# Layer entry in quarter pieces, fewer idle products, reordered output tails in a two-layer attention kernel

## The edit

The outputs of the 64 tail channels are multiplied, added and stored before those of the 128. The small products of "gt" alternate between the two column halves. The transposes to tokens, of both layers, fill one bank completely before the next. "bkl" becomes four uses to a half, each of 256 columns, with transposes, copies and subtractions by quarter. The idle products around layer 1's group sums go from 10 ahead and 10 behind to 4 ahead and 5 + 7 behind. The key `("bkl", 0, 0)` of KEEP_CLOCK stays, while the uses of that kind now have four parts.

```diff
-KEEP_CLOCK = {("gn", 0): 2, ("in", 0, 0): 4, ("bk", 0, 0): 9, ("gn", 1): 10, ("in2", 0, 0): 10,
+KEEP_CLOCK = {("gn", 0): 2, ("in", 0, 0): 4, ("bk", 0, 0): 9, ("gn", 1): 4, ("in2", 0, 0): 7,
               ("bkl", 0, 0): 5, ("proj", Q0, 0): 6, ("proj", VT, 0): 8}
+KEEP_BEHIND_SUMS = 5
...
-        ps.add(range(8), [("in2", hf, j) for hf in range(2) for j in range(2)] + [("bkl", 0, kt) for kt in range(2)]
-               + [("proj", *p) for p in PROJ_EARLY] + [("bkl", 1, kt) for kt in range(2)] + [("proj", *p) for p in PROJ_LATE])
+        ps.add(range(8), [("in2", hf, j) for hf in range(2) for j in range(2)] + [("bkl", 0, j, kt) for j in range(2) for kt in range(2)]
+               + [("proj", *p) for p in PROJ_EARLY] + [("bkl", 1, j, kt) for j in range(2) for kt in range(2)] + [("proj", *p) for p in PROJ_LATE])
...
-            for dst, src in ((y[0:C0, :], X0), (y[C0:C, :], X1)):
+            for dst, src in ((y[C0:C, :], X1), (y[0:C0, :], X0)):
...
+                if layer:
+                    idle = ps.claim(pe, ("in2", 0, 1))
+                    for _ in range(KEEP_BEHIND_SUMS):
+                        mm(idle[:, 0:128], ident, ident)
...
-                for blk in range(BLK):
-                    cols, at = slice(128 * blk, 128 * blk + 128), C * (blk % 2)
-                    pe.transpose(both[blk // 2][:, at:at + C0], src0[:, hf, cols], ident)
-                for blk in range(BLK):
-                    cols, at = slice(128 * blk, 128 * blk + 128), C * (blk % 2)
-                    last = pe.transpose(both[blk // 2][:, at + C0:at + C], src1[:, hf, cols], ident[0:C1, 0:C1])
-                    if blk % 2:
-                        last.then_inc(ps.filled((kind, hf, blk // 2)), 1)
+                for j in range(2):
+                    for blk in (2 * j, 2 * j + 1):
+                        cols, at = slice(128 * blk, 128 * blk + 128), C * (blk % 2)
+                        pe.transpose(both[j][:, at:at + C0], src0[:, hf, cols], ident)
+                    for blk in (2 * j, 2 * j + 1):
+                        cols, at = slice(128 * blk, 128 * blk + 128), C * (blk % 2)
+                        last = pe.transpose(both[j][:, at + C0:at + C], src1[:, hf, cols], ident[0:C1, 0:C1])
+                    last.then_inc(ps.filled((kind, hf, j)), 1)
...
+            def quarters_to_channels(hf):
+
+                for j in range(2):
+                    both = [claim(("bkl", hf, j, kt)) for kt in range(2)]
+                    ps.wait_taken(pe, ("in2", hf, j))
+                    for kt, (n, cols) in enumerate(((C0, slice(0, C0)), (C1, slice(C0, C)))):
+                        for b in range(2):
+                            last = pe.transpose(both[kt][0:n, 128 * b:128 * b + 128], hn[:, hf, 2 * j + b, cols], ident)
+                        last.then_inc(ps.filled(("bkl", hf, j, kt)), 1)
...
-                for own in (slice(0, 64), slice(64, 128)):
-                    mm(bank[own, C:2 * C], a0[:, C0:C], wps[:, 0, :], stop=False)
-                    last = mm(bank[own, C:2 * C], a1[:, C0:C], wps[:, 1, :], start=False)
+                for k, a in enumerate((a0, a1)):
+                    for own in (slice(0, 64), slice(64, 128)):
+                        last = mm(bank[own, C:2 * C], a[:, C0:C], wps[:, k, :], start=(k == 0), stop=(k == 1))
...
-            add(*tail_terms, lambda hf: ("lp", 1), stop=True)
+            ps.wait_taken(pe, ("lp", 1))
             add_tail(lambda hf: tail_w[:, hf, C0:C], tail_terms[1], stop=True).then_inc(ps.filled(("y", "tail")), 1)
+            add(*tail_terms, stop=True)
...
-                for kt, dst in enumerate((nch[:, HT * hf:HT * hf + HT], ncb[0:C1, HT * hf:HT * hf + HT])):
-                    copy(dst, ps.wait_full(act, ("bkl", hf, kt))[0:(C0, C1)[kt], :]).then_inc(nc_ready, 1)
+                for j in range(2):
+                    pix = slice(HT * hf + QT * j, HT * hf + QT * j + QT)
+                    for kt, dst in enumerate((nch[:, pix], ncb[0:C1, pix])):
+                        copy(dst, ps.wait_full(act, ("bkl", hf, j, kt))[0:(C0, C1)[kt], 0:QT]).then_inc(nc_ready, 1)
...
-                pix = slice(HT * hf, HT * hf + HT)
-                lower_parts("bkl", hf, (nch[:, pix], ncb[0:C1, pix]), (ncl[:, pix], ncb[C1:128, pix]), lambda kt: (nc_ready, 2 * hf + kt + 1))
+                for j in range(2):
+                    pix = slice(HT * hf + QT * j, HT * hf + QT * j + QT)
+                    for kt, (up, low) in enumerate(((nch[:, pix], ncl[:, pix]), (ncb[0:C1, pix], ncb[C1:128, pix]))):
+                        use = ("bkl", hf, j, kt)
+                        dve.wait_ge(nc_ready, 4 * hf + 2 * j + kt + 1)
+                        dve.tensor_tensor(low, ps.bank(use)[0:(C0, C1)[kt], 0:QT], up.bitcast(F32), ALU.subtract).then_inc(ps.freed(use), 1)
...
             for hf in HALVES:
+                pix = X1[:, HT * hf:HT * hf + HT]
+                dve.tensor_tensor(pix, ps.wait_full(dve, ("y", "tail"))[64 * hf:64 * hf + 64, :], pix, ALU.add).then_inc(y_ready, 1)
+            for hf in HALVES:
                 pix = X0[:, HT * hf:HT * hf + HT]
                 dve.tensor_tensor(pix, ps.wait_full(dve, ("y", hf))[:, :], pix, ALU.add).then_inc(y_ready, 1)
-            for hf in HALVES:
-                pix = X1[:, HT * hf:HT * hf + HT]
-                dve.tensor_tensor(pix, ps.wait_full(dve, ("y", "tail"))[64 * hf:64 * hf + 64, :], pix, ALU.add).then_inc(y_ready, 1)
```

More of the change, by code:

```diff
@@ L445, in swin_and_channel_attention @@
         HALVES = range(2)
+        QT = HT // 2
         SQUARES_AT, POOL_AT = 16, 13
@@ L810, in project @@
                 bank = claim(use)
-                for kt in range(2):
-                    ps.wait_taken(pe, ("bkl", hf, kt))
+                for j in range(2):
+                    for kt in range(2):
+                        ps.wait_taken(pe, ("bkl", hf, j, kt))
                 pix = slice(HT * hf, HT * hf + HT)
@@ L940, in _ @@
             for hf, tiles_due in enumerate((PROJ_EARLY, PROJ_LATE)):
-                to_channels("bkl", hf, hn, lambda j: ps.wait_taken(pe, ("in2", hf, j)))
+                quarters_to_channels(hf)
                 for due in tiles_due:
```

## The program it belongs to

```python
# x: (8, 192, 32, 32); per core one image, 192 channels x 1024 pixels
x = x + L0(_gn(x), ...)   # layernorm, 8x8 shifted-window attention, projection, layernorm, GELU MLP
x = x + L1(_gn(x), ...)   # the layer that most of the change is in:
    xn  = (x - mu) / sqrt(var + 1e-5) * ln_w + ln_b          # over channels
    qkv = dwconv(einsum('bchw,oc->bohw', xn, w_qkv), w_dw)   # 3x3 depthwise
    attn = relu(einsum('bhcn,bhdn->bhcd', qn, kn) * temperature)   # channel attention, 24x24 a head
    LP  = relu(resized pooled v);  HP = depthwise 3x3 / 5x5 / 7x7 of v
    out = Ch ** -0.5 * einsum('bhcd,bhdn->bhcn', attn, v) + qn * HP + LP
    out = einsum('bchw,oc->bohw', out, w_proj)
# _gn: group norm over 32 groups of 6 channels, without weights
```

## Where the time went without the edit

| | |
|---|---|
| measured, three runs | 187.26 us median (186.04 to 187.34) |
| profiled execution | 187.42 us |
| its span, slowest core | 185.6 us (cores 183.8 to 185.6) |
| TensorE busy | 168.8 us (91%) |
| VectorE busy | 141.7 us (76%) |
| ScalarE busy | 100.1 us (54%) |
| GpSimd busy | 78.0 us (42%) |
| granted TensorE clock, mean of a core | 0.981 to 0.989 |

### Its profile

The page is one execution under the profiler, slowest core; times in us unless marked ns, Lnnn a source line. Parts: engine busy times, 40 slices in busy tenths (PEclk is TensorE's granted clock), DMA queues, the critical chain, the costliest instruction groups (busy, mean ns, idle before and its releaser), DMA issues. The chain is left out here.

```text
span 185.6 us, 3788 instructions; the slowest of 8 cores (183.8 to 185.6 us)
## 1 busy us (share of the span) xinstructions
PE 168.8 (91%) x1430; PEld 126.6 (68%) x1430; DVE 141.7 (76%) x329; ACT 100.1 (54%) x209; POOL 78.0 (42%) x141
## 2 busy tenths in 40 slices
PE   0199999999999999999999959999999999999991
PEld 0199997789889998887799748786346833385320
DVE  0636964399997889788882773999999989999423
ACT  0059356618775769344000386268999993965300
POOL 8110499940611212002601360000999999994000
PEclk9999996999999999999999999999999999999999
DMA  5999300000000000000000000002024910000005
GB/s 153 253 307 316 88 5 0 2 4 4 4 0 4 0 4 0 0 2 0 0 4 0 0 0 4 0 0 68 5 59 112 206 32 4 2 0 0 0 0 170
DMA packets 2627, 8.38 MB, mean 45 GB/s; under 512 B 393, under 2 KB 542, under 8 KB 2610
## 3 DMA queue, kind: packets, MB, share of 16 engines
q1 hardware_dynamic: 2610, 8.15, 16.3%
HBM read 5.17 MB, written 0.79 MB: 32 GB/s over the span
## 5 line engine op out<-in xcount | busy, mean ns | idle before, releaser
L592 PE MATMUL bank<-first_constants 128*128 128x128 f32 x108 | 17.3, 322 | 8.5 <-DMA first_constants<-in_first 8.5
L592 PEld LDWEIGHTS bank<-first_constants 128*128 128x128 f32 x108 | 15.8, 230 | 8.7 <-DMA first_constants<-in_first 8.5
L522 POOL TENSOR_TENSOR rs<-ve,neg_half 128x2 f32<-128x2 f32 x12 | 8.5, 706 | 26.0 <-DVE ve L1293 25.6
L573 POOL TENSOR_TENSOR image<-image,h 128x512 f32<-128x512 f32 x8 | 10.0, 1273 | 19.9 <-ACT h L1164 19.8
L1511 DVE SCALAR_TENSOR_TENSOR bank<-vt_padded,first_constants,bank 128x512 f32<-128x512 f32 x22 | 14.8, 746 | 0.0
L1086 ACT ACTIVATE hid<-bank,bias 128x512 f32<-128x512 f32 x12 | 8.1, 684 | 8.3 <-PE bank L592 8.2
L1489 DVE SCALAR_TENSOR_TENSOR image<-raw,first_constants,image 128x512 f32<-128x512 f32 x16 | 10.9, 745 | 0.1
L1004 ACT ACTIVATE h<-X,gnb,grs 128x512 f32<-128x512 f32 x2 | 1.5, 807 | 15.9 <-POOL gnb L515 15.9
L573 POOL TENSOR_TENSOR image<-image,hp 128x512 f32<-128x512 f32 x8 | 10.0, 1273 | 0.0
L583 POOL TENSOR_TENSOR hp_tail<-hp_tail,h 128x512 f32<-128x512 f32 x7 | 9.2, 1314 | 0.7
L592 PE MATMUL bank<-both,w1s 128*128 128x512 f32 x24 | 9.3, 390 | 0.0
(11 more groups left out here) (272 smaller groups left out, 522.4 us busy)
## 6 DMA issues: line engine op xcount, KB each, us to landing
late_constants<-in_late SPq DMA_DIRECT2D x1, 996.0 KB
w_in<-in_w SPq DMA_DIRECT2D x1, 768.0 KB, 10.8
wqkv_in<-in_wqkv SPq DMA_DIRECT2D x1, 704.0 KB, 9.1
wl_in<-in_wl SPq DMA_DIRECT2D x1, 640.0 KB, 13.8
v_edges<-v_padded SPq DMA_DIRECT2D x2, 315.0 KB, 5.4
v_edges<-v_padded SPq DMA_DIRECT2D x2, 288.0 KB, 3.7
X<-in_x SPq DMA_DIRECT2D x1, 512.0 KB, 4.8
out_y<-X SPq DMA_DIRECT2D x2, 256.0 KB, 2.1
```

The source lines that it names most:

```text
L522: chain.done(gp.tensor_tensor(rs[:, h, own], ve[:, h, own], neg_half[:, own], ALU.pow))
L573: gp.tensor_tensor(dst, dst, image(products[n % RING]), ALU.add).then_inc(taps_kq, 1)
L592: return pe.matmul(dst, lhsT, rhs, start=start, stop=stop, skip_group_check=True)
```

## Measured

Change in run time: +1.2%.

| | before | after |
|---|---|---|
| median | 187.3 us (186.04 to 187.35) | 189.65 us (188.6 to 189.92) |
| ratio, 95% interval | | 1.0124 (1.0087 to 1.0162) |
| spans of the cores, profiled execution | 183.8 to 185.6 us | 184.7 to 188.1 us |
| granted TensorE clock, mean of a core | 0.981 to 0.989 | 0.973 to 0.991 |

A forecast was written before the change was run, and what follows sets the result against it. VectorE was taken to bound the last third. Gains of 1.9 (entry), 0.4 and 0.4 us (end) less 0.4 (middle) gave 2.3 us, or 185.0; 0.4 added for the clock's fall gave 185.4 us, range 183.9 to 187.2.

The forecast's parts named there:

- the chance of that fall: Layer 1's entry: granted clock falls where five idle products vanish, 2.5 us longer, 187.5 us; somewhat less likely than not, 0.4 added.
- The entry's gain: Layer 1's entry, up to its first projection: earlier group sums, bank filling and smaller pieces together gain 1.9 us.
- Sums earlier: Layer 1's entry: with four idle products ahead, not ten, the group sums start at about 98.4 us, 1.1 us gained.
- banks one by one: Layer 1's entry: filling banks one by one brings the token statistics forward by about 0.25 us.
- pieces of 256 columns: Layer 1's entry: the subtraction, cut in 256-column pieces, overlaps the copies, about 0.6 us gained.
- The loss in the middle: Value-tail filters wait for the copy of the last projection's bank, about 0.9 us on TensorE, partly absorbed; 0.4 charged.
- limit of the last third: Last third of the kernel: VectorE hardly waits from first to last tap, so bringing layer 1's first projection forward counts.
- the reordered end: End of the kernel: paired half-width products and earlier tail additions gain 0.4 us each.
- the additions: End: tails' sums added while TensorE works, one 0.69 us addition follows, not two; less the larger last store, 0.4 us gained.
- alternating small products of the weighing: Weighing at the end: eight half-width products run in pairs on the two column halves, 0.4 us gained.

## Afterwards

### Why the prediction was wrong

The forecast was 185.4 us, faster by 1%; the time was 189.65 us, slower by 1.2%.

**The main cause.** The change renames the uses of a bank, and a table that asks for five idle products ahead of one of them keeps the old name. These products vanish, TensorE stands idle for 1.48 us there, and on six of the eight cores the granted clock falls to 0.50 behind it, 1.2 GHz instead of 2.4, on the way to layer 1's first projection. Taking these five products out of the kernel before, and nothing else, cost 1.6 us (188.79 against 187.16 us), with a wait of 2.28 us and the fall on every core; putting them back into the changed kernel brought it from 189.65 to 188.44 us, without any fall from 104 us on. By the ratios to the kernel before this is half to three quarters of the loss. The Trainium skill, "TensorE: Matmul & The Clock Gate", section "What's actually happening", has a gate that sets the array's rate by how busy TensorE has recently been; these two runs agree, with 0.50 in the windows behind the missing products and 1.00 where they stand.

**The step that failed: the chance of that fall.** The prediction named this very fall, as the strongest way to no gain, but held it for less likely than not and added 0.4 us for it; counted in full, it was to cost 2.5 us and give 187.5. It came on six of eight cores. Its price was put too high: cores that met it alone needed 14.5 to 14.8 us from the inputs of the sums to the first tap, against 15.4 before the change and 13.5 with the clock held, so 1.0 to 1.3 us. But the prediction took the fall as one: with fewer idle products around the group sums the clock falls there as well, on four cores, two of which met both and needed 16.2 us. That early fall is not explained by a wait: TensorE shows as busy without a gap ahead of it, with products of one and two columns and four idle ones between. The slowest of eight cores sets the time, so a fall that some cores meet counts in full. Even the 187.5 us are 2.1 us short of what was measured; the rest is the early fall, layer 0, the middle and the weighing.

**What was left out: layer 0.** The new order of the transposes to tokens was counted only as a gain in layer 1 (0.25 us). It also acts in layer 0, where TensorE still runs at its slow pace: alternating between 128 and 64 channels stretches the sixteen transposes of both halves to 4.03 us (2.4 to 3.3 before), and the idle products behind them, which took 2.27 us on four cores before, run slow on all eight. With the old order there alone the changed kernel took 188.38 us. With the idle products as well, 187.66 us, a ratio of 1.0013 to the kernel before: these two make up the loss. What the entry and the end gain then still goes to the early fall, on seven of eight cores, and to the middle.

**The entry's gain was right where the clock held.** Sums earlier, banks one by one and pieces of 256 columns were to bring 1.1, 0.25 and 0.6 us, 1.9 in all. With the five products back, cores without a fall needed 13.5 us for the stretch instead of 15.4, and the three parts were 1.2, 0.2 and 0.5 us.

**The loss in the middle was larger than charged.** The wait for the bank that held the last projection was forecast as 0.9 us and measured as 0.89, but only 0.4 us was charged, as part of it was to be absorbed where TensorE waits anyway; the stretch from the first tap to the edge products grew by 1.4 us (36.4 to 37.9 on the slowest cores). There was little to absorb it. The prediction held VectorE for the limit of the last third, but before the change TensorE waited for it at most 0.35 us ahead of the weighing, and not at all on four cores; with the change the weighing starts 19.9 us behind the edge products on seven cores, without a wait for VectorE. The pieces of 256 columns, counted only as a gain, also cost: in the second half, between the taps, TensorE waits 0.65 us for four subtractions where it waited 0.28 for two. Together with the bank's wait this is 1.3 us up to the value-tail filters. Yet without the bank's wait the stretch stayed as long: with the filters in a bank that is free early, the wait went and the edge transfers were waited for instead, 1.0 to 1.6 us. With the five idle products and layer 0's old order in as well, moving the filters' bank shortened the stretch by 0.5 us and the time by 0.3, within the noise.

The transfers take longer: the edge products start 9.8 to 10.2 us behind the first issue of the series on the seven cores that wait for it, 9.2 to 9.8 on five cores before the change. In the changed kernel the first edge transfer's issue takes 0.84 to 1.54 us (0.6 before), 1.38 on core 0, and the engines' traffic stops there for some 0.5 us. Before the change it was the transfer ahead of it that was slow to issue, 0.60 to 1.32 us (0.6 after). These are lines of the DMA view of core 0: the share of the engines in 40 slices of 0.2 us from 139 to 147 us (the hole is at 143), and two queues from 136 to 155 us (packets, MB, share):

```profile
DMA  0000000000040899969920099959989695959696
...
q8 instruction: 1, 0.02, 0.4%
q14 instruction: 1, 0.01, 0.1%
```

The kernel before has no entry for q14 there. The Trainium skill, "CRC Debugging", section "Comparing the Two Runs", puts the refills of the instruction sequencers on queue 14. The row agrees that there was one, but it does not make the hole: in narrower windows its packet comes at about 147 us, four us behind the hole, and over 5 us behind the start of the slow issue on every core. The packet of q8 comes within half a microsecond ahead of that issue on all eight cores; the kernel before has one too, and what it does was not tried. Why the transfers take longer stays open.

**The end brought half.** 0.8 us was forecast for the reordered end. From the weighing to VectorE's last addition it is 0.75 us less, but the last store is now the larger one and ends 0.3 us later behind it, so 0.45 us is left, close to the 0.4 forecast for the additions. The alternating small products of the weighing, forecast as 0.4 us, brought nothing: twelve records took 1.70 us before and 1.69 after. The weight loads of its eight half-width records, on core 0 before and after, say why:

```profile
170.87 0.53 PEld L592 LDWEIGHTS bank<-late_constants,a 128*64 128x64 f32 x8 [0.23 <-issue]
...
171.15 0.52 PEld L594 LDWEIGHTS bank<-late_constants,a 128*64 128x64 f32 x8 [0.23 <-issue]
```

Each of these loads takes 137 ns (median), eight in a row would take 1.1 us, and they are through in 0.53 us before the change already: the two column halves ran in pairs before they were put in turn. The term was for something that the kernel before had.

So the change had some 2.3 us of gains (1.9 in the entry, seen with the clock held, and 0.45 at the end), and lost them and 2.3 us more: to the clock in the entry, to layer 0, and to the middle. The early fall was not undone by itself (ten idle products ahead of the sums again): its price, 1.4 us on the cores that meet it, is read from the cores of one run, and whether the products ahead of the sums or those behind them hold the clock was not tried.

### What to carry to other kernels

Where a table is looked up by name with a default of nothing, a renamed use drops its entry without a word: check in the trace that the rows of the old entry are still there. Idle products that look like slack can hold the clock, so when removing or moving them, look at the granted clock on every core; with eight cores, a fall that is likely on one is nearly sure in the time. A helper that is shared by two stages has to be costed in both, and at the pace that TensorE has in each. Before a suspect packet or row is blamed, look at where in time it stands, and before an overlap is counted as a gain, look whether the rows have it already.

### What was not expected of the hardware

- A wait of 2.28 us of TensorE in the middle of dense work came ahead of a fall on all eight cores; with five products, 1.38 us together, in that gap there was none.
- A fall also came on four of eight cores behind a stretch in which TensorE shows as busy throughout.
- Switching between transposes of 128 and of 64 channels is not free: sixteen in groups of two took 4.03 us at the slow pace, 3.27 in groups of four.
- The transfers of the values took 9.8 to 10.2 us from their first issue to the products that wait for them, 9.2 to 9.8 before, with the same sizes and the same order of issue.
